# Experts' slots in three chunks of 512, 384 and 384 instead of five of 256, with a ring of four row buffers

**Profile.** The page is one execution under the profiler, slowest core; times in us unless marked ns, Lnnn a source line. Parts: engine busy times, 40 slices in busy tenths (PEclk is TensorE's granted clock), DMA queues, the critical chain, the costliest instruction groups (busy, mean ns, idle before and its releaser), DMA issues.

```text
span 367.7 us, 7244 instructions
## 1 busy us (share of the span) xinstructions
PE 297.8 (81%) x2258; PEld 258.7 (70%) x2258; DVE 274.0 (75%) x1040; ACT 163.3 (44%) x361; POOL 207.8 (57%) x228
## 2 busy tenths in 40 slices
PE   3968989898989898997579999999999999970000
PEld 2746667777777787764348999999999999960000
DVE  7758878888698989896787777777777777766570
ACT  1642364736383737433324555555565555520000
POOL 3000047457777777777777767677677675546000
PEclk9999999999999999999998999999999999995555
DMA  7789999412121211110041123233332335071999
GB/s 182 218 332 405 388 422 411 134 42 86 51 74 44 77 45 61 36 53 26 17 109 45 41 58 90 79 100 98 93 102 81 97 95 176 30 264 36 381 352 293
DMA packets 38629, 52.60 MB, mean 143 GB/s; under 512 B 5238, under 2 KB 31958, under 8 KB 36544
## 3 DMA queue, kind: packets, MB, share of 16 engines
q1 hardware_dynamic: 31936, 41.43, 33.3%
q0 software_dynamic: 6656, 10.72, 9.1%
HBM read 22.95 MB, written 33.16 MB: 153 GB/s over the span
## 4 chain that ended last, share of the span: by engine, by line
PE 68%; DVE 14%; DMA 7%; issue 3%; ACT 2%; POOL 1%; SPq 1%; POOLq 0%; DVEq 0%
PE bank L755 29%; PE bank L594 4%; PE bank L550 4%; PE bank L612 4%; DMA pair_late<-shares 3%; PE bank L557 3%; PE bank L575 3%; PE bank L542 3%; DVE top_idx L1116 2%; PE bank L763 2%; DMA shares<-yo,row_tokens 2%; PE bank L525 2%; PE bank L797 2%; PE bank L584 2%; PE bank L602 2%
## 5 line engine op out<-in xcount | busy, mean ns | idle before, releaser
L485 POOL DMA_INDIRECT places<-xs,spot x128 | 125.3, 979 | 89.9 <-issue 87.7
L505 POOL DMA_INDIRECT shares<-yo,row_tokens x80 | 79.3, 991 | 39.6 <-issue 16.9
L1330 DVE SCALAR_TENSOR_TENSOR hid_lo<-bank,hid_hi 128x512 fp32r<-128x512 f32 x80 | 55.3, 692 | 20.3 <-ACT hid_hi L965 19.2
L965 ACT ACTIVATE hid_hi<-bank 128x512 fp32r<-128x512 f32 x80 | 47.9, 598 | 19.6 <-PE bank L755 14.7
L755 PE MATMUL bank<-rt_hi,w_hi 128*128 128x256 f32 x160 | 48.8, 305 | 0.0
L755 PE MATMUL bank<-hid_hi,w_hi 128*128 128x256 f32 x160 | 48.5, 303 | 0.0
L755 PE MATMUL bank<-hid_lo,w_hi 128*128 128x256 f32 x160 | 45.2, 283 | 0.0
L755 PE MATMUL bank<-rt_lo,w_hi 128*128 128x256 f32 x160 | 45.2, 283 | 0.0
L755 PE MATMUL bank<-hid_hi,w_lo 128*128 128x256 f32 x160 | 45.2, 282 | 0.0
L755 PE MATMUL bank<-rt_hi,w_lo 128*128 128x256 f32 x160 | 45.2, 282 | 0.0
L972 ACT COPY yt<-bank 128x256 f32<-128x256 f32 x40 | 14.9, 373 | 42.9 <-PE bank L755 42.9
(11 more groups left out here) (157 smaller groups left out, 641.3 us busy)
## 6 DMA issues: line engine op xcount, KB each, us to landing
shares<-zeros SPq DMA_DIRECT2D x8, 1024.0 KB, 14.7
places<-empty SPq DMA_DIRECT2D x8, 720.0 KB, 9.3
rows<-places SPq DMA_DIRECT2D x40, 144.0 KB, 2.2
xs<-in_L_attn_x_dram SPq DMA_DIRECT2D x8, 512.0 KB, 4.9
pair_early<-shares SPq DMA_DIRECT2D x4, 1024.0 KB, 5.0
pair_late<-shares SPq DMA_DIRECT2D x4, 1024.0 KB, 8.7
out_dram<-xs SPq DMA_DIRECT2D x8, 512.0 KB, 6.1
w<-L_ffn_experts_inter_dram SPq DMA_DIRECT2D x8, 256.0 KB, 7.9
```

What stands on the lines that cost most here:

```text
L485: g.indirect_dma_start(out=places, out_offset=bass.IndirectOffsetOnAxis(ap=spot[:, b.n, k, t:t + 1], axis=0), in_=xs[:, b.n, t, :], in_off ...
L505: g.indirect_dma_start(out=shares, out_offset=bass.IndirectOffsetOnAxis(ap=row_tokens[:, c % KEPT, k:k + 1], axis=0), in_=yo[:, c % KEPT, ...
L965: f(hid_hl[0][:, v, 2 * h:2 * h + 2, :].rearrange("p i n -> p (i n)"), bank[2 + 2 * v + h][:], ACT.Relu).then_inc(h_hi_ready, 1)
L1330: v.scalar_tensor_tensor(out=lo, in0=bank[2 + 2 * w + h][:], scalar=0.0, in1=hi.bitcast(F32), op0=ALU.max, op1=ALU.subtract).then_inc(h_lo ...
```

**Old kernel.**

| what | value |
|---|---|
| time, median of 3 runs | 372.34 us (369.05 to 376.17) |
| profiled execution, span | 367.7 us |
| TensorE busy | 297.8 us (81%) |
| VectorE busy | 274.0 us (75%) |
| ScalarE busy | 163.3 us (44%) |
| GpSimd busy | 207.8 us (57%) |
| mean granted TensorE clock | 0.943 |

**Reference program.**

```python
# x [8, 1024, 128]; w_qkv [384, 128]; w_out [128, 128]; W_router [8, 128]; 8 experts, 128 -> 512 -> 128, all float32
x = x + linear_attention(layernorm(x), w_qkv, w_out)      # 16 heads of 8, elu(q) + 1 and elu(k) + 1
h = layernorm(x).reshape(T, 128)                          # T = 8192 tokens
capacity = ceil(T / e * 1.25)                             # 1280 slots for each expert
weights_flat = softmax(h @ W_router.T + b_router)
topk_flat = two largest of weights_flat per token, zero elsewhere
order = argsort(-(topk_flat > 0), axis=0, stable=True)    # each expert takes its tokens in order
sorted_idx = order[:capacity]                             # what lies past the capacity is dropped
inputs_tokens = h[sorted_idx] * mask
hmid = relu(einsum('ceh,ehi->cei', inputs_tokens, experts_inter))
out = einsum('cei,eih->ceh', hmid, experts_out) * inputs_weights
x = x + zeros.at[used_tokens].add(out)
```

**Modification.** The slots of an expert are cut into chunks of 4, 3 and 3 tiles of 128 (24 chunks in all instead of 40). Each of the four hidden blocks gets its own PSUM bank, shared by all chunks; `expert_out` has bank 6 and `turn_y` bank 7, where each had half of two banks before. The relu of both engines goes block by block. `rows` is a ring of four buffers of up to four tiles instead of eight buffers of two; `yt` has one buffer instead of two; `yo` keeps eight chunks of four tiles instead of sixteen of two. `weigh_out` is one tensor_tensor with a broadcast weight instead of one tensor_scalar per tile. Two batches' pairs instead of four have their place apart from the experts' weights. Buffers are laid out anew. The diff:

```diff
--- before.py
+++ after.py
@@ -103,19 +103,22 @@
     HD = D // HEADS
     CAP = -(-NB * S * 5 // (E * 4))
     ET = CAP // P
-    PAIR = 2
-    NCH = ET // PAIR
+    SPLIT = (4, 3, 3)
+    NCH = len(SPLIT)
+    BASE = tuple(sum(SPLIT[:m]) for m in range(NCH))
+    BIG = max(SPLIT)
+    RING = 4
     IB = I // P
     PAY = D + 2 * E
     ROWS = NB * S * TOP
     ON = D + HEADS
     AHEAD = 2
     CHUNKS = E * NCH
-    KEPT = 16
-    EARLY = 4
+    KEPT = 8
+    EARLY = 2
     WIDE = 4
     COLD = (2,)
-    assert D == P and CAP % P == 0 and ET % PAIR == 0 and TC * P == 512
+    assert D == P and CAP % P == 0 and sum(SPLIT) == ET and TC * P == 512 and KEPT == E
 
     x_v = x.rearrange("b (p t) d -> b p t d", p=P)
     out_v = out.rearrange("b (p t) d -> b p t d", p=P)
@@ -123,7 +126,6 @@
     shares_v = shares.rearrange("(b p t) d -> b p (t d)", b=NB, p=P)
     places = nc.dram_tensor("places", [E * CAP, PAY], F32).ap()
     blank_v = places.rearrange("(e p t) c -> e p (t c)", e=E, p=P)
-    places_v = places.rearrange("(e m p t) c -> e m p (t c)", e=E, m=NCH, p=P)
     w2_v = w_exp_out.rearrange("e (c p) h -> e p c h", p=P)
 
     with ExitStack() as ctx:
@@ -178,9 +180,9 @@
         limit = sb("limit", [P, NCH])
         needs = sb("needs", [P, NCH, E], I32)
         ends = sb("ends", [P, NB - 1], I32)
-        rows = sb("rows", [P, E, PAIR, PAY])
+        rows = sb("rows", [P, RING, BIG, PAY])
         w2 = sb("w2", [P, 2, IB, D])
-        row_tokens = sb("row_tokens", [P, KEPT, PAIR], I32)
+        row_tokens = sb("row_tokens", [P, KEPT, BIG], I32)
 
 
 
@@ -190,7 +192,8 @@
         w2_hl = [sb(f"w2_{h}", [P, E, IB, D], F32R) for h in ("hi", "lo")]
         with nc.sbuf_tensor("x1t", [P, CH, 512], F32) as x1t:
             pass
-        rt_hl = [sb(f"rt_{h}", [P, 2, PAIR * P], F32R) for h in ("hi", "lo")]
+        yt = sb("yt", [P, BIG * P])
+        sb("yt_rest", [P, BIG * P])
         with nc.sbuf_tensor("w_raw", [P, 4, P], F32) as w_raw:
             pass
         with nc.sbuf_tensor("short", [P, NCH, E, NB - 1], F32) as short, \
@@ -199,10 +202,10 @@
                 nc.sbuf_tensor("last_chunk", [P, NB - 1, E], F32) as last_chunk, \
                 nc.sbuf_tensor("last_of", [P, NB - 1], F32) as last_of:
             pass
-        yt = sb("yt", [P, 2, PAIR * P])
+        sb("w_raw_room", [P, 4, P])
         with nc.sbuf_tensor("w1", [P, E, I], F32) as w1:
             pass
-        hid_hl = [sb(f"hid_{h}", [P, 2, IB, PAIR * P], F32R) for h in ("hi", "lo")]
+        pair_early = sb("pair_early", [P, EARLY, TILES, TOP, D])
         with nc.sbuf_tensor("empty", [P, ET, PAY], F32) as empty, \
                 nc.sbuf_tensor("zeros", [P, TILES * TOP * D], F32) as zeros, \
                 nc.sbuf_tensor("wr_raw", [E, P], F32) as wr_raw, \
@@ -210,16 +213,22 @@
                 nc.sbuf_tensor("ones_f", [P, P], F32) as ones_f, \
                 nc.sbuf_tensor("centre", [P, P], F32) as centre:
             pass
-        yo = sb("yo", [P, KEPT, PAIR, D])
-
-        with nc.sbuf_tensor("pair_early", [P, EARLY, TILES, TOP, D], F32) as pair_early:
+        yo = sb("yo", [P, KEPT, BIG, D])
+
+        with nc.sbuf_tensor("hid_hi", [P, 2, IB, BIG * P], F32R) as hid_hi, \
+                nc.sbuf_tensor("hid_lo", [P, 2, IB, BIG * P], F32R) as hid_lo:
             pass
+        hid_hl = [hid_hi, hid_lo]
         xn = sb("xn", [P, 2, TILES, D + 1])
         xt = sb("xt", [P, CH, 512])
         kx = sb("kx", [P, CH, 512])
         qx = sb("qx", [P, CH, 512])
         phik = sb("phik", [P, CH, 512])
         phiqt = sb("phiqt", [P, 2, CH, 512])
+        with nc.sbuf_tensor("rt_hi", [P, 2, BIG * P], F32R) as rt_hi, \
+                nc.sbuf_tensor("rt_lo", [P, 2, BIG * P], F32R) as rt_lo:
+            pass
+        rt_hl = [rt_hi, rt_lo]
         on = sb("on", [P, CH, 512])
         ot = sb("ot", [P, CH, 512])
 
@@ -264,7 +273,7 @@
             sem(s) for s in ("landed", "limits_set", "counts_made", "needs_chain", "needs_set", "ends_chain",
                              "ends_set", "stored"))
 
-        rows_in = [sem(f"rows_in{e}") for e in range(E)]
+        rows_in = [sem(f"rows_in{r}") for r in range(RING)]
         w1_in, centre_set = sem("w1_in"), sem("centre_set")
         w1_centred, w1_hi_ready, w1_lo_ready = sem("w1_centred"), sem("w1_hi_ready"), sem("w1_lo_ready")
         w2_in = [sem(f"w2_in{u}") for u in range(2)]
@@ -369,9 +378,12 @@
             sp.wait_ge(needs_set, 1)
             for c in range(CHUNKS):
                 m, e = divmod(c, E)
-                wait(sp, yo_ready, c - E + 1)
+                wait(sp, yo_ready, c - RING + 1)
                 sp.wait_ge(landed, sp.value_load(needs[0:1, m, e:e + 1], min_val=1, max_val=NB))
-                sp.dma_start(rows[:, e].rearrange("p t c -> p (t c)"), places_v[e, m]).then_inc(rows_in[e], ON_QUEUE)
+                first, t = e * CAP + BASE[m] * P, SPLIT[m]
+                sp.dma_start(rows[:, c % RING, 0:t].rearrange("p t c -> p (t c)"),
+                             places[first:first + t * P].rearrange("(p t) c -> p (t c)", p=P)
+                             ).then_inc(rows_in[c % RING], ON_QUEUE)
 
             sp.wait_ge(ends_set, 1)
             for b in range(NB):
@@ -419,8 +431,9 @@
             g.iota(pair_id[:], pattern=[[TOP * S, NB], [TOP, TILES]], base=0, channel_multiplier=TOP * TILES,
                    allow_small_or_imprecise_dtypes=True).then_inc(payload_ids, 1)
 
-            g.iota(limit[:], pattern=[[PAIR * P, NCH]], base=PAIR * P, channel_multiplier=0,
-                   allow_small_or_imprecise_dtypes=True).then_inc(limits_set, 1)
+            for m in range(NCH):
+                ins = g.memset(limit[:, m:m + 1], float((BASE[m] + SPLIT[m]) * P))
+            ins.then_inc(limits_set, 1)
 
             def arrived(b):
 
@@ -494,14 +507,15 @@
 
             def settled(c):
 
-                pool.wait_ge(shared[c % KEPT], (c // KEPT + 1) * (PAIR * ON_QUEUE))
+                m = c // E
+                pool.wait_ge(shared[c % KEPT], (BASE[m] + SPLIT[m]) * ON_QUEUE)
                 pool.sem_inc(stored, 1)
 
             pool.wait_ge(zeros_stored, NB * ON_QUEUE)
             for c in range(CHUNKS):
                 pool.wait_ge(yo_ready, c + 1)
                 pool.sem_inc(pool_going, 1)
-                for k in range(PAIR):
+                for k in range(SPLIT[c // E]):
                     g.indirect_dma_start(
                         out=shares,
                         out_offset=bass.IndirectOffsetOnAxis(ap=row_tokens[:, c % KEPT, k:k + 1], axis=0),
@@ -756,45 +770,45 @@
                 return ins
 
             def turn_rows(c):
-                e, v = c % E, c % 2
-                pe.wait_ge(rows_in[e], (c // E + 1) * ON_QUEUE)
+                v = c % 2
+                pe.wait_ge(rows_in[c % RING], (c // RING + 1) * ON_QUEUE)
                 wait(pe, rt_lo_ready, c - 1)
-                for k in range(PAIR):
-                    ins = turn(bank[v][:, k * P:(k + 1) * P], rows[:, e, k, 0:D], ident[:])
+                for k in range(SPLIT[c // E]):
+                    ins = turn(bank[v][:, k * P:(k + 1) * P], rows[:, c % RING, k, 0:D], ident[:])
                 ins.then_inc(r_turned, 1)
 
             def hidden(c):
-                e, v = c % E, c % 2
+                e, v, n = c % E, c % 2, SPLIT[c // E] * P
                 if c == 0:
                     keep_clock(8, b_o1)
                     pe.wait_ge(w1_lo_ready, E)
-                if c == 1:
-                    pe.wait_ge(needs_set, 1)
                 pe.wait_ge(rt_lo_ready, c + 1)
                 for i in range(IB):
-                    ins = products(bank[2 + 2 * v + i // 2][:, (i % 2) * 256:(i % 2) * 256 + PAIR * P],
-                                   [[w[:, e, i * P:(i + 1) * P] for w in w1_hl]], [[r[:, v, :] for r in rt_hl]])
-                    if i % 2:
-                        ins.then_inc(h_made, 1)
+                    if c == 0 and i == 2:
+                        pe.wait_ge(needs_set, 1)
+                    wait(pe, h_lo_ready, (c - 1) * IB + i + 1)
+                    products(bank[2 + i][:, 0:n],
+                             [[w[:, e, i * P:(i + 1) * P] for w in w1_hl]],
+                             [[r[:, v, 0:n] for r in rt_hl]]).then_inc(h_made, 1)
 
             def expert_out(c):
 
-                e, v = c % E, c % 2
+                e, v, n = c % E, c % 2, SPLIT[c // E] * P
                 if c == 0:
                     pe.wait_ge(w2_lo_ready, E)
-                if c == 1:
+                pe.wait_ge(h_lo_ready, (c + 1) * IB)
+                wait(pe, yt_ready, c)
+                products(bank[6][:, 0:n],
+                         [[w[:, e, i, :] for w in w2_hl] for i in range(IB)],
+                         [[h[:, v, i, 0:n] for h in hid_hl] for i in range(IB)]).then_inc(e_made, 1)
+
+            def turn_y(c):
+                if c == 0:
                     pe.wait_ge(places_read, NB)
-                pe.wait_ge(h_lo_ready, c * 2 + 2)
```

(63 more changed lines are left out.)

**Estimate beforehand.** The prediction took TensorE, never resting in the experts' stage, as the bound before, and a closed load-to-weighing loop after. 48 us of waits, minus 4 us of products, plus 1 us at the end made 45 us: 416 us, range 398 to 430.

**Outcome.** The kernel now needs 16.1% more time.

| | before | after |
|---|---|---|
| time, median | 374.07 us (4 runs, 369.05 to 376.17) | 432.56 us (4 runs, 426.93 to 435.38) |
| ratio after / before | | 1.161 (95% interval 1.150 to 1.172) |
| profiled execution, span | 367.7 us | 433.7 us |
| mean granted TensorE clock | 0.943 | 0.895 |

The account below looks back on a forecast made before the run.

Parts of the forecast that it names:

- the loop: Experts' stage: load of chunk c+2 waits for weighing of c-2, idling TensorE 2.4 us in 20 rounds, 48 us.
- fewer, wider products: Experts' stage, TensorE: 960 products become 576 with the same columns, 0.013 us saved for each of 384, 5 us.
- end of the kernel: Last chunk: three scatters instead of two and six late pairs instead of four, adding 1 us.
- The term that failed: Experts' stage, TensorE: products priced at 2.4 GHz (granted clock 1.00), the wait at 2.4 us of idle per round.
- The number 416: Whole kernel: predicted time of 416 us, range 398 to 430, with 0.91 on slower.
- The forecast's way to the other side: Experts' stage: relu and weighing end sooner, the loop never closes, only the saving stays, 368 us; within 2% had 0.05.

**Why the prediction was right about the loop and wrong about the time.**

**The main cause.** The change cuts the ring of row buffers from eight to four. The load of chunk c+2 then has to wait for the weighing of chunk c-2, which VectorE does only after the relu of chunk c, and TensorE needs those rows a single `expert_out` later. Load, transposes, products, relu, weighing and the next load stand in one closed chain, once per chunk. A fifth buffer, with all the rest of the change kept, brought the time from 432.6 to 366.6 us, 0.986 of the kernel before (0.978 to 0.994). The ring of four put alone into the kernel before made it 505.9 us. So the small ring is the cause of the loss, shown from both sides. Of the 58.3 us that the experts' stage lost, 48.3 us are TensorE waiting in this loop and 14.0 us its slower clock behind the waits, less 4.0 us that the rest of the change saved.

**The sum, step by step.** The experts' stage took 133.4 us before and 191.7 us after, 58.3 us more. The forecast added up a saving, a wait and a longer end to 45 us. The runs split the measured difference in this way:

| term | predicted | measured | from |
|---|---|---|---|
| fewer, wider products | -4 us | -4.0 us | stage of 133.4 before, 129.4 with five buffers and all the rest of the change |
| TensorE waiting in the loop | +48 us | +48.3 us | 129.4 with five buffers, 177.7 with four and TensorE kept busy |
| TensorE at 1.2 GHz behind the waits | none | +14.0 us | 177.7 with TensorE kept busy, 191.7 as changed |
| end of the kernel | +1 us | +0.9 us | 38.9 us from the last `turn_y` to the end before, 39.8 us after (40.1 with five buffers, 40.7 with TensorE kept busy) |

Each measured term is the difference of two single executions.

- *The saving* was forecast as 5 us in one place and 4 us in the sum, from 0.013 us for each of 384 products. With five buffers a round was 6.4 us for 512 slots and 4.85 us for 384, where the forecast had 6.3 and 4.9; the two small errors cancel.
- *The loop.* The forecast had rounds of 8.7 us for 512 slots and 7.3 us for 384. With TensorE's clock held up they are 8.7 to 9.3 us (8.9 on average) and 7.2 to 7.5 us. That the sum agrees to 0.3 us is in part luck, as its links erred both ways. In a round of 384 of the changed kernel at full clock (302.66 to 310.00 us) the transposes took 0.56 us (0.35 forecast), from there to the end of the weighing it was 3.73 us (4.0), the issue of the next load 0.56 us (0.6), its landing 2.45 us (2.3) and the signal to TensorE 0.04 us (0.1). The forecast also overlooked a second way through the middle of the round, as long as the one through `hidden` and the relu (which ended at 305.82 us): VectorE worked from 303.75 to 306.95 us on the low parts of the new rows, those of `hidden` and the weighing, one behind the other. The Trainium skill, DMA: Bandwidth & Descriptors, section "Anatomy of one DMA — SWDGE (gpsimd) path", fits a transfer as about 2.0 us fixed plus its bytes at 436 GB/s; by that these loads would take an estimated 2.7 us for 288 KB and 2.5 us for 216 KB. The trace has medians of 2.9 and 2.5 us, so it agrees within 0.2 us, although the loads here are issued by SyncE and the section's fit is of transfers issued by GpSimd.
- *The term that failed* is the clock: the sum put 2.4 us of idle TensorE down as idle time only, and let its products run at full clock afterwards. In the trace after, products of 512 columns behind a wait start 0.43 us apart and the granted clock is 0.50 (229.7 to 233.0 us, 240.3 to 243.2 us), until it is 1.00 again. The slow products of `hidden` then become the longest link: a round of 384 slots is 8.6 to 9.0 us with them against 7.3 to 7.5 us without, and eight of the nineteen rounds between two waits have them. The mean granted clock from 205 to 392 us was 0.92; a loss of (1 - 0.92) x 187 us is an estimate of 15 us, and the measured term is 14.0 us. Eight idle products ahead of each wait for rows, which kept TensorE busy for 38.0 us more, took the kernel from 432.6 to 416.8 us and the granted clock of the stage to 1.00. By the medians this gain is 15.8 us, by the ratios to the kernel before (1.161 and 1.124, of about 371 us) it is 14 us, and their intervals (1.150 to 1.172 and 1.109 to 1.139) leave its size open by some us, but not its sign.
- *The number 416.* The forecast described this kernel with its clock held up, which took 416.8 us. That the two agree within a microsecond is luck: the sum itself, 372.3 + 45, gives 417, the landing and the other links erred both ways, and the kernel before scatters by 10 us.
- *The clock elsewhere.* The Trainium skill, TensorE: Matmul & The Clock Gate, section "HAM oscillation — how this bites in real kernels", describes a loop that waits for a DMA in every round and starts the next round's products at half clock. This trace agrees in kind, but not for every round: eight of nineteen had them. The kernel before had shown a sign of it, in its profile just ahead of the experts' stage (us, busy time and instructions of PE, PEld, DVE, ACT and POOL, granted clock, DMA share, GB/s):

```profile
188.00:192.00 4.00, 1.39 (x22) 0.72 (x20) 3.51 (x27) 0.26 (x1) 3.08 (x4) 1.00 0.65 165
192.00:196.00 4.00, 4.00 (x18) 2.03 (x15) 3.59 (x17) 0.65 (x2) 3.09 (x4) 0.57 0.47 121
```

TensorE was busy for 1.39 of 4 us, and in the next 4 us, all busy, its granted clock was 0.57.
- *The forecast's way to the other side* was that the relu and the weighing end early enough for the loop never to close, and only the saving is left (368 us). They don't: every one of the 20 loads that follow the first four was waited for, 2.2 us on average.
- *The rest of the change.* One bank for each hidden block, a relu block by block, a single `yt`: with five row buffers TensorE's only waits in the stage are two of 1.1 us together, in the drain of the last chunks, and the kernel before has the same two with 0.9 us.

**What to carry to other kernels.**

Count a ring of buffers in rounds of the slowest engine: add up the latencies from "buffer free" to "data used" and on to "buffer free again", with the engines' own order of work, and compare with the work of as many rounds as the ring has to spare; here one buffer decided between 367 and 433 us. When a wait opens on TensorE in every round, price it twice, once for the idle time and once for the half clock behind it, above all where the slowed products are a link of the loop. To tell the two prices apart, fill the wait with idle products that end before it does: what comes back is the clock's share. List the links of each engine in its own order of work: here VectorE's queue was as long a way from the rows to the weighing as TensorE's products.

**What the runs showed of the hardware that was not expected.**

Waits of about 2 us on TensorE were enough to bring its clock down, but not each time: in the changed kernel the wait of 2.17 us that ended at 219.69 us was followed by products 0.23 us apart, the one of 1.95 us that ended at 260.29 us by products 0.43 us apart. So the length of one wait doesn't tell what comes behind it. With the waits filled so that none was longer than 1.0 us, the granted clock was 1.00 from 205 to 372 us.

Executions of the changed kernel spread over 8.5 us (426.93 to 435.38), those with the waits filled over 3.7 us (415.84 to 419.50), and those with five buffers over 1.7 us, four executions each. The dips behind the waits can't be the only source of such a spread, as the kernel before, whose profile has a granted clock of 1.00 from 205 to 320 us, spreads over 10 us (369.05 to 379.02). What makes it is not shown.
